# The look-ahead's value weights in one transfer, not two halves

### What is the reference?

```
def castle_attention(q, k, v, qu, ku, vu, scale):
    qk   = (q * scale) @ k.T                      # per head, causal
    la   = where(causal, 0, sigmoid((qu * scale) @ ku.T))
    su   = la_b @ vu_b                            # per block of 128 keys
    p    = softmax(qk - silu(su))
    return p @ v

xn = layernorm(x)                                 # 512 x 128 on each core
qu, ku, vu, q, k, v = split(xn @ w_qkv)           # w_qkv 128 x 6144 f32, 8 heads of 128
x  = x + layernorm(castle_attention(...) @ w_out)
x  = x + layernorm(moe(layernorm(x)))             # 15 experts, top 3, and a shared one
```

### What was edited?

The two loads of the look-ahead's value weights, 128 rows of 2 KB each, with a semaphore each, become one load of 128 rows of 4 KB with one semaphore. ScalarE's two roundings, left and right half, both wait for that one. Nothing else is changed.

```diff
-        s = {... for n in names + ["w_vu_right"] + ["w_" + n for n in QKVS]}
+        s = {... for n in names + ["w_" + n for n in QKVS]}
...
             sp.dma_start(x_in[:, :, :], xv).then_inc(s["x_loaded"], 16)
             at = QKVS["vu"] * 1024
-            sp.dma_start(w_raw["vu"][:, columns(0)], w_qkv[:, at:at + 512]).then_inc(s["w_vu"], 16)
-            sp.dma_start(w_raw["vu"][:, columns(1)], w_qkv[:, at + 512:at + 1024]).then_inc(s["w_vu_right"], 16)
+            sp.dma_start(w_raw["vu"], w_qkv[:, at:at + 1024]).then_inc(s["w_vu"], 16)
             for n in order:
...
             def value_weights_high(half):
 
-                act.wait_ge(s["w_vu_right" if half else "w_vu"], 16)
+                act.wait_ge(s["w_vu"], 16)
                 a(wu_hi[:, columns(half)], w_raw["vu"][:, columns(half)], ACT.Copy).then_inc(s["wu_hi_made"], 1)
```

More of the change, by code:

```diff
@@ L298, in castle_moe @@
             cwt_made cwt_moved bias_made bias_moved hid_made hid_ready ye_made ye_added ye_weighed shared_added shared_joined ffn_normed ffn_centred result_ready tile_ready last_ye""".split()
-        s = {n: ctx.enter_context(nc.semaphore(n)) for n in names + ["w_vu_right"] + ["w_" + n for n in QKVS]}
+        s = {n: ctx.enter_context(nc.semaphore(n)) for n in names + ["w_" + n for n in QKVS]}
         def p_blocks(dst, src, u, slots):
```

### Where does the old version spend its time?

How to read it: one execution, slowest core, us unless ns; L and a number is a source line. 1 busy time by engine, 2 the same in 40 slices (tenths; PEclk the granted TensorE clock), 3 DMA queues, 4 the chain that set the end, 5 groups by cost and what they waited for, 6 DMA issues and landing times.

```text
span 129.2 us, 2664 instructions; the slowest of 8 cores (128.3 to 129.2 us)
## 1 busy us (share of the span) xinstructions
PE 122.5 (95%) x923; PEld 116.1 (90%) x923; DVE 94.4 (73%) x315; ACT 87.4 (68%) x231; POOL 52.9 (41%) x87
## 2 busy tenths in 40 slices
PE   6999999999999999999999999999999999999940
PEld 6997899978899999999999989998999999999930
DVE  0665474756896989586887799898772698974892
ACT  3134566477697899889895876965968856666600
POOL 6326000160133647475647474525601373249201
PEclk9999999999999999999999999999999999999995
DMA  3999995290000000000000000000000000001001
GB/s 92 203 147 322 318 297 162 70 257 13 5 5 0 0 0 5 0 0 0 3 5 0 0 0 3 5 0 0 3 0 5 0 0 0 0 5 42 2 0 41
DMA packets 7661, 6.49 MB, mean 50 GB/s; under 512 B 576, under 2 KB 6752, under 8 KB 7648
## 3 DMA queue, kind: packets, MB, share of 16 engines
q1 hardware_dynamic: 7504, 6.26, 18.0%
q10 hardware_dynamic: 144, 0.07, 0.2%
HBM read 6.06 MB, written 0.26 MB: 49 GB/s over the span
## 4 chain that ended last, share of the span: by engine, by line
PE 76%; DMA 8%; issue 5%; DVE 3%; POOL 2%; SPq 1%; ACT 1%; POOLq 1%; DVEq 0%
PE bank L531 14%; PE bank L533 14%; PE bank L532 14%; DMA vp_mid<-in_w_qkv 8%; PE bank L793 7%; PE bank L630 7%; PE bank L599 6%; PE bank L841 4%; PE bank L822 3%; PE bank L646 2%; POOL late L473 2%; PE bank L587 1%; PE bank L609 1%; DVE work L1254 1%; PE bank L755 1%
## 5 line engine op out<-in xcount | busy, mean ns | idle before, releaser
L435 POOL TENSOR_SCALAR work<-work,row_inv 128x512 f32<-128x512 f32 (+3 forms) x32 | 16.9, 533 | 16.8 <-DVE row_inv L1262 16.8
L969 ACT ACTIVATE work<-work,neg_max 128x512 f32<-128x512 f32 (+3 forms) x32 | 17.7, 555 | 8.3 <-DVE neg_max L1254 8.3
L1043 ACT ACTIVATE vu<-bank,b 128x256 f32<-128x256 f32 x32 | 14.3, 475 | 4.3 <-PE bank L533 4.2
L793 PE MATMUL bank<-w,vu 128*128 128x128 f32 x116 | 16.5, 277 | 0.0
L1254 DVE CUSTOM_DVE_ANT_0 work<-bank,work 128x512 f32<-128x512 f32 (+3 forms) x32 | 14.9, 481 | 1.8 <-POOL work L426 1.5
L420 POOL TENSOR_TENSOR rstd<-var_eps,half_power 128x2 f32<-128x2 f32 x8 | 5.6, 701 | 22.6 <-DVE var_eps L1172 22.4
L793 PEld LDWEIGHTS bank<-w,vu 128*128 128x128 f32 x116 | 14.7, 191 | 0.2
L1427 DVE SCALAR_TENSOR_TENSOR late<-bank,qu_t,late 128x128 f32<-128x128 f32 x40 | 11.2, 343 | 2.7 <-PE bank L793 2.5
L1198 DVE TENSOR_TENSOR p_lo<-bank,p_hi 128x384 fp32r<-128x384 f32 (+2 forms) x26 | 12.2, 490 | 1.1 <-ACT p_hi L981 1.0
L630 PE MATMUL bank<-ident,work 128*128 128x128 f32 x80 | 11.7, 275 | 0.0
L981 ACT ACTIVATE p_hi<-bank 128x384 fp32r<-128x384 f32 (+2 forms) x26 | 10.8, 456 | 0.5 <-PE bank L630 0.3
(11 more groups left out here) (172 smaller groups left out, 373.7 us busy)
## 6 DMA issues: line engine op xcount, KB each, us to landing
w<-in_w_qkv SPq DMA_DIRECT2D x2, 512.0 KB, 12.6
late<-in_eW SPq DMA_DIRECT2D x1, 960.0 KB
w<-in_eW SPq DMA_DIRECT2D x1, 960.0 KB
work<-in_w_qkv SPq DMA_DIRECT2D x2, 256.0 KB, 5.3
work<-in_w_qkv SPq DMA_DIRECT2D x1, 512.0 KB, 9.7
vp_mid<-in_w_qkv SPq DMA_DIRECT2D x1, 512.0 KB, 10.6
vp_last<-in_w_qkv SPq DMA_DIRECT2D x1, 512.0 KB, 11.3
late<-in_w_out SPq DMA_DIRECT2D x1, 512.0 KB, 12.5
```

Of the source, the lines that this page charges most:

```text
L435: g.tensor_scalar(probs(u, c), probs(u, c), row_inv[:, c:c + 1], 1.0, ALU.mult, ALU.mult).then_inc(s["row_normed"], 1)
L793: last = mm(YE_BANK[k % len(YE_BANK)][:, tile(t)], hidden[:, e, tile(t)], w2[:, e, :], start=True, stop=True)
L969: a(probs(u, c), probs(u, c), ACT.Exp, bias=neg_max[:, c:c + 1], scale=-1.0, accum_out=row_sum[:, c:c + 1]).then_inc(s["row_exped"], 1)
L1043: a(hidden[:, e, 0:w], HID_BANK[k % len(HID_BANK)][:, 0:w], ACT.Relu, bias=b1[:, e:e + 1]).then_inc(s["hid_ready"], 1)
```

### What were the times without the change?

| | before |
|---|---|
| median of 3 runs | 130.83 us (130.60 to 130.86) |
| profiled execution, its own time | 130.91 us |
| span of the slowest core (core 2) | 129.2 us |
| spans of all cores | 128.3 to 129.2 us |
| TensorE matmuls, busy | 122.5 us (95%) |
| VectorE, busy | 94.4 us (73%) |
| ScalarE, busy | 87.4 us (68%) |
| GpSimd, busy | 52.9 us (41%) |

### What was predicted before the run?

TensorE, busy 95% of the span, was taken to bound the kernel. Core 2, setting the time, would turn its key weights 0.4 to 1.0 us later, adding about 0.7 us: 131.5 us, range 130.6 to 132.1.

### Did it help?

The kernel now needs 2.1% more time.

The changed kernel takes 133.49 us (median of 4 runs, 132.93 to 134.13) against 130.85 for the kernel before in the same comparison: 2.64 us more, a ratio of 1.0207 with a 95% interval of 1.0180 to 1.0234. (Single executions in the chip's slower state, such as one of the kernel before at 145.57 us, are left out of every ratio.) The forecast was 131.5 us.

A forecast was written before the change was run, and what follows sets the result against it.

The forecast's parts named there:

- the late product: TensorE's first product waits for the whole load; key weights turned 0.4 to 1.0 us later on core 2, about 0.7 added.
- the left half's arrival moves to that of the whole: Value weights' load: the whole lands when the right half did, 8.56 us on core 3, at most about 9.2 on core 2.
- a late start is carried to the end: All work after the first 14 us queues behind it; core 3 turned key weights 0.78 us earlier, span 0.7 us shorter.
- what TensorE's idle time costs behind itself: TensorE after its wait for the first product: the prediction has no term for this.
- the way from landing to product: ScalarE's high part, 0.63 us, VectorE's two subtractions of 0.42 us and handovers: about 1.5 us to the first product.
- The way to the other side: 4 KB rows and one issue fewer land the whole by about 7.2 us, no product late: 130.4 us; chance of faster 0.16.

### Why the prediction had the direction right and the size wrong

The forecast was slower, by 0.7 us and within 130.6 to 132.1 us; it was slower, by 2.64 us, at 133.49. The direction came by the forecast mechanism, a late first product; over a third of the loss came by one that the forecast did not have. **The main cause of the measured outcome is that ScalarE can round the left half of the value weights only when the whole has landed, so that TensorE's first product starts 1.5 us late; and that on the cores that set the time, where TensorE had idled for over 2 us by then, its granted clock fell to 0.50 for some 3 us.** With five more filler matmuls, which shorten the idle time and change nothing else, the changed kernel took 132.46 us. By that run about 1.0 of the 2.64 us are the low clock and 1.65 the late product. The profiled execution alone has 1.4 for the clock (spans of 131.7 us on the slowest core and 130.3 on one as late that kept its clock) and 1.1 for the lateness (130.3 against 129.2 before); the split depends on how late the latest of the eight landings comes.

- **That the left half's arrival moves to that of the whole, at 8.6 to 9.2 us on the late cores: right.** ScalarE started its rounding at 7.46 to 8.92 us in the changed kernel, at 8.82 on core 2. With two loads of 2 KB rows again, but one wait for both, the kernel took 134.30 us, a ratio of 1.0241 (1.0169 to 1.0313), so the loss is there without the longer rows and with both issues. Whether 4 KB rows land a few tenths of a us earlier stays open.
- **That a late start is carried to the end: right.** With a full clock and no wait for the key weights, the span is the first product's start and 119.5 us: core 1 before, 9.18 and 128.7; core 1 after, 10.74 and 130.3; the last core of the changed kernel with five more fillers, 11.51 and 131.0. Seven more fillers in the kernel before, which made its latest product start at 10.59 in place of 9.18 us, cost 1.07 us, since waits for the key weights that some cores had before fell away.
- **The step that failed, a term put at nothing: what TensorE's idle time costs behind itself.** The prediction added up durations at full clock and never asked what 2 us without a matmul do to the granted clock. On cores 0 and 2 (idle for 2.37 and 2.04 us) passes then took 0.43 us in place of 0.23, and their spans are the first product's start and 121.0 us, so 1.5 us more than on core 1, which had idled for 1.93 us and kept its clock. Core 2 set the kernel's time in the profiled execution, with core 0 0.1 us behind.
- **A term that was mis-sized: the late product, forecast at 0.4 to 1.0 us, measured at 1.1 us in the profiled execution and at 1.65 with the five fillers.** One part is the way from landing to product, taken as 1.5 us by VectorE's two subtractions. It took 1.81 us on core 2 (8.82 to 10.63) and 1.82 on core 0, since the product also waits for GpSimd's subtraction, 0.97 us from 9.50 on core 0, so to 10.47, when the two that it needs of VectorE had ended at 10.22. The other part is that the forecast took core 2 for the one that sets the time: there the lateness came to 0.93 us, within the forecast. Before, the left half landed so early that its scatter did not count, and first products lay within 0.74 us (8.44 to 9.18). Now TensorE waits for it on every core, those starts lie 1.46 us apart (9.28 to 10.74), and the kernel pays for the latest of eight: with the five fillers it landed at 9.69 us, later than the 9.2 that was allowed for. This term alone, at 132.46 us, already lies outside the range.
- **The way to the other side, a landing at about 7.2 us through longer rows: it did not come.** The whole landed at 7.46 to 8.92 us in the changed kernel's profile, and with five more fillers at 6.97 to 9.69; one early core does not help, as the latest sets the time.

Put together for core 2, from 129.2 to 131.7 us: the first product 1.49 us later, less 0.56 us that core 2 lost before by waiting, nearly all for the key weights (129.2 - 9.14 - 119.5), and which the delay hides, and 1.57 us of low clock (131.7 - 10.63 - 119.5), make 2.5.

### What carries over to other kernels?

Two halves of a load with a semaphore each were worth more here than the issue they cost, since the first half lets something start: the second half is needed only after four value groups. When a change makes TensorE wait, price the wait twice, once as lateness and once as what the granted clock does behind it, and look at every core, as the kernel's time is that of the worst one. Where filler matmuls bridge a wait, their number belongs to that wait, and a change that lengthens it has to add some.

### What did the runs show of the hardware that was not expected?

- The granted clock fell behind short idle times: 1.95, 2.04 and 2.37 us were enough on some cores, while 1.93 and even 2.66 us on others left it at 1.00. Over the profiles of the changed kernel and of the two kernels in which ScalarE waited for two loads and no fillers were added, 15 of the 16 idle times from 1.95 us up had such a fall behind them, and none of the shorter ones. What set the one of 2.66 us apart is not shown.
- Each such fall cost 1.3 to 1.6 us of the core's span, for the idle times of 1.95 to 3.38 us alike. The two cores with 3.79 us were at 0.50 up to 17 and 18 us, lost 2.3 and 2.6 us, and ended last, at 134.3 us.
- The fall came after the idle time was over: on core 2 of the changed kernel the first passes behind it still took 0.23 us, and those from 12.0 us on 0.43.
- With a second wait ahead of ScalarE's first activation the table load of 1.28 us started at 8.73 us in place of 0.79, when the weights had landed; the kernel with it took 136.18 us, and the one with a single wait for the same two loads 134.30.
